# Layer 0 edge loop: the vector engine takes a batch's message ahead of the next batch's hidden layer, and the tensor engine waits once for both halves

**Trace summary.** The page is one execution under the profiler, slowest core; times in us unless marked ns, Lnnn a source line. Parts: engine busy times, 40 slices in busy tenths (PEclk is TensorE's granted clock), DMA queues, the critical chain, the costliest instruction groups (busy, mean ns, idle before and its releaser), DMA issues. The chain is left out here.

```text
span 6867.5 us, 121910 instructions
## 1 busy us (share of the span) xinstructions
PE 5046.1 (73%) x25774; PEld 3747.7 (55%) x25775; DVE 4371.0 (64%) x13310; ACT 2701.8 (39%) x7732; POOL 3188.9 (46%) x3886
## 2 busy tenths in 40 slices
PE   4730999984473668888884499949998997888484
PEld 3520666664342456666663366634646775666474
DVE  7771788874585679999997477753432114888503
ACT  0010777763014236666663011113623332887321
POOL 1776777766562068888881300033310000777202
PEclk8565999996795689999996799979997998999697
DMA  9121444453784122222221455524510001666253
GB/s 371 53 69 48 119 119 120 120 110 92 183 239 103 48 58 62 61 62 62 62 61 26 147 184 190 186 91 142 155 58 15 13 9 41 161 161 160 38 182 108
DMA packets 845471, 736.65 MB, mean 107 GB/s; under 512 B 406316, under 2 KB 743462, under 8 KB 844914
## 3 DMA queue, kind: packets, MB, share of 16 engines
q1 hardware_dynamic: 636386, 377.52, 19.8%
q0 software_dynamic: 124736, 296.50, 15.6%
q10 hardware_dynamic: 84176, 60.72, 2.7%
HBM read 520.38 MB, written 216.16 MB: 107 GB/s over the span
## 5 line engine op out<-in xcount | busy, mean ns | idle before, releaser
L994 POOL DMA_INDIRECT l3e_rows<-table,l3e_idx x440 | 433.7, 986 | 788.1 <-DVE l3e_idx L1016 660.5
L994 POOL DMA_INDIRECT l0e_rows<-table,l0e_idx x440 | 436.2, 991 | 121.1 <-issue 100.6
L994 POOL DMA_INDIRECT l1e_rows<-table,l1e_idx x440 | 427.2, 971 | 118.3 <-issue 117.8
L3115 ACT ACTIVATE l1e_weighted<-l1e_rows,l1e_power 128x64 f32<-128x64 f32 x1760 | 462.9, 334 | 14.7 <-ACT l1e_power L3106 7.3
L768 POOL DMA_INDIRECT records_by_src<-l0n_rec_src,l0n_pos_at_src x390 | 397.4, 1019 | 115.4 <-issue 108.8
L1256 PE MATMUL l0e_ps_w<-l0e_wf,l0e_hidT 128*128 128x256 f32 x1760 | 410.7, 386 | 0.3 <-PE l0e_ps_s L1267 0.3
L1256 PEld LDWEIGHTS l0e_ps_w<-l0e_wf,l0e_hidT 128*128 128x128 f32 x1760 | 326.4, 190 | 124.2 <-issue 84.1
L2053 DVE SCALAR_TENSOR_TENSOR net_x<-l2fe_ps_y,l2f_mix,net_x 128x256 f32 x200 | 96.8, 484 | 424.1 <-PE l2fe_ps_y L1980 363.4
L3056 PE MATMUL l1e_ps_row<-net_ident,l1e_logit 128*128 128x128 f32 x1760 | 277.4, 281 | 67.8 <-DVE l1e_tile_top L2975 48.5
L3246 POOL TENSOR_TENSOR l1e_e<-l1e_e,l1x_att 128x512 f32<-128x512 f32 x220 | 280.2, 1274 | 99.3 <-DVE l1e_e L3229 96.5
L2592 POOL DMA_DIRECT2D outputs<-l1fg_y x32 | 23.0, 718 | 651.3 <-DVE l1fg_y L2543 595.0
(11 more groups left out here) (762 smaller groups left out, 14819.3 us busy)
## 6 DMA issues: line engine op xcount, KB each, us to landing
counts<-l1f_total ACTq DMA_DIRECT2D x272, 128.0 KB, 4.0
l1fg_w_in<-in_L_ffn_W SPq DMA_DIRECT2D x32, 1024.0 KB
l1fg_w_out<-in_L_ffn_W SPq DMA_DIRECT2D x32, 1024.0 KB
records_by_dst<-l0n_blank_dst SPq DMA_DIRECT2D x1, 32560.0 KB
l3e_rec<-records_by_dst SPq DMA_DIRECT2D x110, 296.0 KB, 3.5
l2d_counts<-counts SPq DMA_DIRECT2D x208, 128.0 KB, 2.3
l2d_counts<-counts POOLq DMA_DIRECT2D x192, 128.0 KB, 2.9
l3fg_w_in<-in_L_ffn_w SPq DMA_DIRECT2D x16, 1024.0 KB, 4.9
```

The source lines that it names most:

```text
L994: pool.indirect_dma_start(at(self.rows[b], k, self.width), None, self.table, bass.IndirectOffsetOnAxis(self.idx[b][:, k:k + 1], 0)).then_i ...
L3115: act.activation(out[:, h, 0:each], g.rows[b][:, lo:lo + each], ACT.Copy, scale=power[b][:, m * heads + h:m * heads + h + 1])
```

**Old kernel.**

| what | value |
|---|---|
| median of 3 runs | 6859.1 us (6855.81 to 6869.05) |
| the profiled execution's own time | 6869.05 us |
| span of the profile | 6867.5 us |
| share of the span: PE, DVE, ACT, POOL | 73%, 64%, 39%, 46% |
| first and last hide matmul of the edge loop (L1247) | 688.4 us and 1507.9 us after the start |
| busy from 700 to 1500 us: PE, DVE, ACT, POOL, of each 100 us | about 94, 80, 74, 79 us |
| granted TensorE clock from 700 to 1500 us | 1.00 |

**Computes.**

```python
def _L0_gnn_ref(x, rbf, dist_cut, idx_i, idx_j, W_in2f, Wf1, bf1, Wf2, bf2, Wo1, bo1, Wo2, bo2):
    def ssp(x):
        return jax.nn.softplus(x) - LOG2
    h = x @ W_in2f
    Wij = ssp(rbf @ Wf1 + bf1) @ Wf2 + bf2
    Wij = Wij * dist_cut
    x_ij = h[idx_j] * Wij
    m = jax.ops.segment_sum(x_ij, idx_i, num_segments=n_atoms)
...
x = x + _L0_gnn_ref(_layernorm(x, axis=-1), edge_attr_64, edge_weight1, src, dst, ...)
```

**Change tried.** VectorE's order in a round becomes find(T), hot(T-1), message(T-3), hide(T-2), add(T-4). TensorE's `hide` waits once, ahead of both of its matmuls, for both halves of VectorE's hide of the batch before; so far each matmul waited for its own half.

```diff
--- before.py
+++ after.py
@@ -1219,7 +1219,7 @@
                                              ps_s[:, k, 0:D], ALU.mult, ALU.add).then_inc(total_ready, 1)
 
             skewed(dve, (0, lambda q, i, b: g.find(dve, q, i, b)), (1, lambda q, i, b: g.hot(dve, q, i, b)),
-                   (2, hide), (3, message), (4, add))
+                   (3, message), (2, hide), (4, add))
 
         @block.tensor
         def _(pe):
@@ -1241,9 +1241,9 @@
 
             def hide(q, i, b):
                 pe.wait_ge(rbf_ready, q + 2)
+                pe.wait_ge(hid_ready, HC * q + HC)
                 for c in range(HC):
                     half = slice(c * 64, (c + 1) * 64)
-                    pe.wait_ge(hid_ready, HC * q + c + 1)
                     pe.matmul(ps_h[:, c, :], wf1[half, :], rbfT[b][half, :], start=True, stop=True).then_inc(hidden, 1)
 
             def filter(q, i, b):
```

**Effect.** The edit cost 1.2% of the run time.

| kernel | median, us | ratio to before, 95% interval |
|---|---|---|
| before | 6857.77 | |
| changed | 6940.66 (6935.73 to 6944.09) | 1.0117 (1.0103 to 1.0132) |

The change makes the kernel 82.9 us slower, 0.75 us for each of the 110 batches of the layer 0 edge loop. The profile recorded with these runs fell on a disturbed execution (span 7744.7 us), so all rows of the changed kernel here are from a second profile of it, whose execution took 6945.86 us.

A forecast was written before the change was run, and what follows sets the result against it. The prediction took a loop through TensorE and VectorE to bound the changed kernel: 8.3 us per batch against TensorE's 7.43, so 0.87 us times 110 batches, 96 us, giving 6955 us, range 6925 to 6985.

The forecast's parts named there:

- The bound: Layer 0 edge loop before the change: TensorE sets the pace, 7.43 us per batch, its four steps with 0.38 us idle.
- the chain: Edge loop, new order: TensorE hide(q+1), filter(q), VectorE message(q), hide(q+1), TensorE hide(q+2) wait on one another, 8.3 us.
- ring: Same closed loop through TensorE and VectorE: 1.16 us, filter 3.72, second message half 1.60, VectorE's hide 1.41, about 0.4.
- the pace of before: TensorE's batch in the unchanged edge loop, taken from one hide to the next: 7.43 us.
- handovers: Three passes between engines plus semaphore instructions between VectorE's message and hide: about 0.4 us per batch, an estimate.
- the subtraction: Edge loop: 8.3 us against 7.43, so 0.87 us more per batch; times 110 batches, 96 us.
- The way to the other side: VectorE's idle time absorbs the move, its hide done within TensorE's 7.43 us; time stays 6859 us; same 0.04.

**Why the prediction was right, and where its sum was off.**

**The bound and the chain were right.** The prediction said that TensorE sets the pace before (7.43 us per batch) and that moving VectorE's message ahead of its hide makes the two engines wait for each other in a ring: TensorE's hide (two matmuls into `ps_h`), its filter (eight into `ps_w`), the second half of VectorE's message, which reads `ps_w`, VectorE's hide, which reads `ps_h`, and TensorE's next hide, which writes it again. The changed kernel's trace has this ring, 1.06 + 3.72 + 0.04 + 1.61 + 0.36 + 1.41 + 0.05 = 8.25 us, and TensorE idles 1.30 us before each hide, released by VectorE's hide, where it idled 0.38 before. This is the main cause of the loss: 6857.8 us became 6940.7 us, ratio 1.0117 (1.0103 to 1.0132). The predicted 6955 us was 14 us high.

**It is the order, not the single wait.** With VectorE's new order alone the kernel took 6945.1 us (ratio 1.0122), the whole loss. With VectorE's hide put between the halves of the message, so that it no longer stands behind the end of the filter, the kernel took 6870.3 us (ratio 1.0013), although VectorE did the same work and half of the message still stood ahead of the hide.

**The ring's length was right, the pace of before was mis-sized.** The prediction summed the ring to 8.3 us, with 0.4 us as an estimate for handovers and 1.16 us from TensorE's hide to its filter; it measured 8.25, with 0.45 and 1.06 for them, so two small misses in part cancel. The step that was off is the subtraction: it took the plain batch of 7.43 us as the pace of before. The mean from the first hide to the last was 7.52 us, as once in the five batches of a loop body a batch takes 7.82 us and TensorE idles 0.77 instead of 0.38 us. In the changed kernel this extra vanishes in TensorE's wait: the longest of five batches there was 8.26. From first to last hide the changed kernel's mean is 8.27 us. So a batch grew by 0.75 us, not 0.87, and 110 times that is 83 us, not 96; 0.09 of the 0.12 us come from the pace of before, the rest from the ring (8.27 for 8.30).

**The way to the other side failed as argued.** The prediction's counter-case was that VectorE's idle time would take up the move. In the changed kernel VectorE does have idle time, but nearly all of it stands before the message (1.51 us in one batch, against 0.36 after it): one more 128x512 addition in each batch placed before the message changed nothing (6942.8 us), and the same addition between message and hide took the kernel to 7093.7 us, part of it through a lower TensorE clock. Idle time of an engine is only of use at the place where it lies.

**The single wait was not free.** The prediction gave it no effect. Beside the new order that holds: a batch takes 8.23 us with two waits and with one. Alone, with the old order, it made TensorE's batch 0.10 us shorter (7.33 instead of 7.43) and the kernel 0.26% slower (6878.95 against 6862.39 us): TensorE ran ahead until VectorE waited for gathered rows, 49.7 us from 700 to 1500 us. In that stretch GpSimd's gathers took 1023 ns each instead of 990. The prediction had not counted GpSimd as a bound beside TensorE, which it is: 7.48 us of gathers and scatters per batch before, without a rest, against TensorE's 7.52. What makes the gathers slower stays open, and the trace shows only 6.8 of the 16.6 us in the loop.

**What to carry to other kernels.**

Before moving a step in a software pipeline, follow the ring: from the moved step to the engine that waits for it, through that engine's own order, back to what the moved step now stands behind. Its length against the present pace gives the price, and an engine that is only 80% busy, as VectorE was here, can still set it. Take the pace of before from the first to the last start over the whole loop, not from one clean batch, since a wait that grows also swallows what the loop's turn cost. And where two engines run at nearly the same pace, a saving on one may only show the other.

**What the runs showed of the hardware that was not expected.**

- **The clock can fall in a loop whose idle gaps are all short.** With gaps of 1.29 us in each batch of 8.23 us, as in the changed kernel, the mean granted clock from 700 to 1500 us was 1.00. With one more addition between message and hide, so gaps of 1.81 to 1.92 us in batches of 8.76 us and more, it fell to 0.50 (1.2 GHz) in some batches and not in others, the filter took up to 5.41 instead of 3.72 us, the stretch's mean was 0.92, and with this came some 80 of the 138 us by which the loop grew over the changed kernel's (the addition alone, 0.53 us times 110, is 58 us). With the single wait alone the clock was 0.51 from 1440 to 1443 us after two gaps of 0.77 and 0.92 us around one hide. So these runs don't give one length of gap at which it falls. The Trainium skill, page "TensorE: Matmul & The Clock Gate", Part 1, says that the default state is throttled and that activity releases it, and describes a kernel in which short idle times between groups of matmuls make the clock swing; these traces agree, with the numbers above.
- **Two 64-row matmuls gain from standing together.** These are TensorE's two hide matmuls, one for each half of the hidden layer. With no wait between them the filter started 1.06 us after the first of them; with a wait that was long satisfied, 1.16 us; with one that was not (VectorE's new order with two waits), 1.71 us. The Trainium skill, page "TensorEngine Tiling (Array Packing)", section Key Properties, says that different tiles of the array can load weights and multiply in parallel; the traces agree, as the pair of 128x512 results took 1.13 us together, hardly more than the 1.12 us that a single one took alone where the second had to wait (then the pair took 1.78 us).
- **A faster TensorE can end later.** With its batch at 7.33 instead of 7.43 us the kernel was 0.26% slower, as GpSimd, which issues its gathers without a rest, was the next bound and made 419 instead of 427 of them in 800 us, at 1023 ns instead of 990. Why they took longer is open.
